# Expert tiles ordered by the batches that begin them, expert weights kept on chip, and work of the next stage placed between the tiles

**Profile.** One profiled execution on the slowest core, in us unless ns is written; L12 is line 12 of the kernel. 1 busy time (PEld: TensorE's weight loads), 2 busy tenths in 40 slices (PEclk: granted clock), 3 DMA queues, 4 the chain that ended last, 5 costly groups with the idle time before them and its releaser, 6 DMA issues.

```text
span 1666.3 us, 32299 instructions
## 1 busy us (share of the span) xinstructions
PE 1229.4 (74%) x8800; PEld 699.5 (42%) x8913; DVE 1150.1 (69%) x3236; ACT 781.9 (47%) x1814; POOL 502.9 (30%) x465
## 2 busy tenths in 40 slices
PE   2588888889887199942467778787878788629993
PEld 1244444445443199941122323232323222219993
DVE  5676786787773566634778788878888788256764
ACT  0155555455555044412256666566666566504441
POOL 3210322322222245532423233424341401224551
PEclk9899999999998599965679999889999999959996
DMA  3321202202200278811220202121211210027885
GB/s 120 106 116 61 89 25 74 92 22 73 92 15 15 90 205 243 247 56 59 65 75 23 80 28 87 43 71 33 81 51 51 62 40 15 14 90 213 244 250 157
DMA packets 114820, 148.79 MB, mean 89 GB/s; under 512 B 17256, under 2 KB 84080, under 8 KB 114525
## 3 DMA queue, kind: packets, MB, share of 16 engines
q1 hardware_dynamic: 85256, 82.75, 15.8%
q10 hardware_dynamic: 20736, 47.49, 10.6%
q0 software_dynamic: 8704, 17.06, 2.9%
HBM read 99.69 MB, written 48.07 MB: 89 GB/s over the span
## 4 chain that ended last, share of the span: by engine, by line
PE 50%; DVE 20%; issue 11%; ACT 9%; DMA 4%; SPq 2%; ACTq 1%; POOL 1%; DVEq 0%; another core or an unknown queue 0%; POOLq 0%
PE ps L1583 8%; PE ps L1422 8%; PE ps L1596 8%; PE ps L1406 7%; PE ps L1388 6%; DVE negmax L1208 5%; ACT shared L698 4%; DMA stacks<-maxparts 2%; PE ps L1448 2%; PE ps L1509 2%; PE ps L1391 1%; SPq L473 1%; PE ps L1409 1%; DVE xn L889 1%; ACT oT L706 1%
## 5 line engine op out<-in xcount | busy, mean ns | idle before, releaser
L1208 DVE TENSOR_REDUCE negmax<-ps 128x1 f32<-128x512 f32 (+3 forms) x864 | 551.1, 662 | 208.7 <-PE ps L1391 113.8
L698 ACT ACTIVATE shared<-ps 128x512 f32<-128x512 f32 (+3 forms) x1024 | 500.7, 519 | 407.7 <-PE ps L1409 211.6
L1388 PE MATMUL ps<-stacks 128*128 128x512 bf16 (+3 forms) x969 | 322.6, 360 | 108.2 <-DVE negmax L1208 67.6
L1406 PE MATMUL ps<-stacks 128*128 128x512 bf16 (+3 forms) x967 | 335.6, 359 | 90.2 <-ACT shared L698 61.4
L1422 PE MATMUL ps<-shared,vones 128*16 128x512 f32 (+3 forms) x2048 | 241.7, 545 | 5.1 <-ACT oT L706 1.6
L1388 PEld LDWEIGHTS ps<-stacks 128*128 128x128 bf16 x1024 | 103.0, 101 | 305.0 <-DVE negmax L1208 204.0
L1406 PEld LDWEIGHTS ps<-stacks 128*128 128x128 bf16 x1024 | 101.5, 100 | 263.1 <-ACT shared L698 198.6
L609 POOL DMA_INDIRECT expert_lists<-rec_out,slots x128 | 126.6, 989 | 243.4 <-DVE rec_out L1174 208.4
L669 POOL DMA_INDIRECT expert_rows<-shared,row_ids x144 | 141.1, 980 | 177.0 <-DVE shared L1330 153.5
L1583 PE MATMUL ps<-shared 128*128 128x128 f32 x1152 | 158.0, 282 | 14.3 <-ACT shared L810 14.3
L815 ACT ACTIVATE shared<-ps,shared 128x128 f32<-128x128 f32 x288 | 89.9, 363 | 164.9 <-PE ps L1583 148.1
(11 more groups left out here) (190 smaller groups left out, 1479.5 us busy)
## 6 DMA issues: line engine op xcount, KB each, us to landing
shared<-in_wstream ACTq DMA_DIRECT2D x144, 322.0 KB
part_blocks<-parts SPq DMA_DIRECT2D x96, 144.0 KB
stacks<-part_blocks SPq DMA_DIRECT2D x64, 216.0 KB
part_blocks<-parts SPq DMA_DIRECT2D x96, 128.0 KB
stacks<-part_blocks SPq DMA_DIRECT2D x64, 192.0 KB
shared<-expert_lists SPq DMA_DIRECT2D x144, 66.0 KB
ystage<-expert_rows SPq DMA_DIRECT2D x16, 256.0 KB, 5.3
shared<-expert_rows SPq DMA_DIRECT2D x16, 256.0 KB
```

Of the source, the lines that this page charges most:

```text
L698: nc.scalar.activation(probs[:, quad % 4, h, 0:w], ps[:, SBANKS + i % EBANKS, 0:w], ACT.Exp, scale=SCALE).then_inc(s["exp_done"], 1)
L1208: nc.vector.tensor_reduce(negmax[:, half, :].rearrange("p (g t q) -> p g t q", g=2, q=NT)[:, g, h0:h0 + nh, q], ps[:, i % SBANKS, 0:nh * w ...
L1388: mm = nc.tensor.matmul(ps[:, i % SBANKS, o:o + w], qstacks[odd][:, first_tile(g) + h, q * P:(q + 1) * P], kstacks[odd][:, first_head(g) + ...
L1406: mm = nc.tensor.matmul(st[:, 0:S - q0], kstacks[odd][:, first_head(g) + h, kt * P:(kt + 1) * P], qstacks[odd][:, first_tile(g) + h, q0:S] ...
```

**Timings so far.**

| what | value |
|---|---|
| time, median of 3 runs | 1668.19 us (1667.23 to 1669.05) |
| the profiled execution, time and span | 1668.29 us and 1666.3 us |
| busy share of the span: PE, DVE, ACT, POOL | 74%, 69%, 47%, 30% |
| PE busy and granted clock, 440 to 700 us | 209.00 of 260.00 us, 0.89 |
| PE busy and granted clock, 700 to 760 us | 27.42 of 60.00 us, 0.69 |
| PE busy and granted clock, 760 to 900 us | 75.40 of 140.00 us, 0.72 |
| mean of a score maximum (L1208, DVE) | 662 ns, 864 of them |
| mean of an exponential of 128x512 or less (L698, ACT) | 519 ns |
| matmuls of attention b's first batch on the chain of waits | L1504 1.26, L1514 2.09 twice, L1526 1.08 four times, L1493 2.07 us |
| share of the chain that ended last | PE 50%, DVE 20%, issue 11%, ACT 9%, DMA 4% |

**Computes.**

```python
x = x + attn_a(layernorm(x))        # causal attention, 16 heads of 8, rotary positions
x = x + ffn(layernorm(x))           # router, then the best 2 of 8 experts for each row
x = x + attn_b(layernorm(x))        # attention with hyperbolic log/exp maps, no causal mask
x = x + ffn(layernorm(x))           # the same experts again

def ffn(x):                                         # 4096 rows
    logits = einsum('tc,ec->te', x, router_w)
    top_w, top_idx = top_k(softmax(logits), 2)      # gates, then normalised to a sum of 1
    h = relu(einsum('tc,efc->tef', x, w1) + b1)     # 128 -> 512, 8 experts
    y = einsum('tef,ecf->tec', h, w2) + b2          # 512 -> 128
    return sum over the two chosen experts of gate * y
```

**Change tried.** An expert's first list tile is now always one of the first 8 tiles; further tiles follow in the order of the batches in which they begin, so that a batch's expert results are complete once about 8 times its number plus 16 tiles are done. The table is computed from the counts after each batch, with small matmuls; the first 8 tiles need no table. The weights of all 8 experts are loaded once per stage, as soon as the last exponentials have ended, and from tile 8 on ScalarE copies a tile's 644 floats per partition into one of four places. In the first expert stage, tiles 16 to 71 are written out one by one, and the preparation of attention b's first two batches (and the norm of the third) is placed between them by the lists in EARLY. In the second one, loads, additions and stores of the results of the first batches stand between the tiles, by LAST.

```diff
-FFN_STEPS = 32
+FFN_STEPS = 14
...
+EARLY_ROUND = 2
+EARLY = {
+    "sp": {("rows", 0): 25, ("rows", 1): 34, ("rows", 2): 46, ("write0", 0): 62, ("write1", 0): 63, ("stack", 0): 65},
+    "pool": {("rows", 0): 22, ("rstd", 0): 24, ("nc", 0): 26, ("rows", 1): 31, ("rstd", 1): 33, ("nc", 1): 35,
+             ("sinh", 0): 37, ("rows", 2): 43, ("rstd", 2): 45, ("nc", 2): 47, ("sinh", 1): 57},
+    "dve": {("rows", 0): 25, ("rstd", 0): 27, ("nc", 0): 29, ("ln", 0): 31, ("proj0", 0): 35, ("proj1", 0): 36,
+            ("rows", 1): 34, ("rstd", 1): 36, ("nc", 1): 38, ("ln", 1): 40, ("square", 0): 38, ("root", 0): 41,
+            ("sinh", 0): 43, ("vproj", 0): 53, ("split", 0): 53, ("rows", 2): 46, ("rstd", 2): 48, ("nc", 2): 50,
+            ("proj0", 1): 55, ("proj1", 1): 56, ("ln", 2): 57, ("square", 1): 58, ("root", 1): 61, ("sinh", 1): 63},
+    "act": {("ln", 0): 30, ("normT", 0): 34, ("square", 0): 37, ("ln", 1): 39, ("root", 0): 40, ("sinh", 0): 42,
+            ("hypT0", 0): 45, ("hypT1", 0): 47, ("hypT2", 0): 49, ("hypT3", 0): 51, ("ln", 2): 52, ("normT", 1): 54,
+            ("square", 1): 57, ("root", 1): 60, ("sinh", 1): 62, ("hypT0", 1): 65, ("hypT1", 1): 67, ("hypT2", 1): 69,
+            ("hypT3", 1): 71},
+    "pe": {("normT", 0): 33, ("proj0", 0): 34, ("proj1", 0): 36, ("hypT0", 0): 44, ("hypT1", 0): 46, ("hypT2", 0): 48,
+           ("hypT3", 0): 50, ("vproj", 0): 52, ("normT", 1): 53, ("proj0", 1): 54, ("proj1", 1): 56, ("hypT0", 1): 64,
+           ("hypT1", 1): 66, ("hypT2", 1): 68, ("hypT3", 1): 70}}
+LAST = {"load": [28, 36, 44, 52, 60, 68], "add": [32, 40, 48, 56, 64], "store": [39, 47, 55, 63, 70]}
+
...
@@ -129,13 +149,14 @@
 
 def prologue_order(ph, eng):
 
-    at = [(PLACE[ph][name] / 2, name) for name in PREP[ph] + PREP_END[ph] + NORM[ph] + ["vcopy0"]]
+    at = [(PLACE[ph][name] / 2, name) for name in (PREP[ph] + NORM[ph] if ph == "a" else []) + ["vcopy0"]]
...
@@ -242,14 +271,19 @@
                                                   **dict(zip(names, shape)))
 
 
-        last_rows = shared[:].rearrange("p (b k t d) -> p b k t d", b=B, k=TOPK, t=NT)
+        last_rows = [stacks_f32[b // 6][:, b % 6 * TOPK * S:(b % 6 + 1) * TOPK * S].rearrange(
+            "p (k t d) -> p k t d", k=TOPK, t=NT) for b in range(B)]
         rec_in = view(0, AHEAD, REC)
-        wbuf = view(AHEAD * REC, AHEAD, WREC)
-        xgT = view(AHEAD * (REC + WREC), 2, P)
-        hidT = view(AHEAD * (REC + WREC) + 2 * P, 2, NF, P)
-        yrow = view(AHEAD * (REC + WREC) + 2 * P + 2 * FF, 4, D)
-        tl = parts[:].rearrange("p j n -> p (j n)").bitcast(F32)[:, 0:4 * TILES * E].rearrange(
-            "p (i n e) -> p i n e", i=4, e=E)
+        wbuf = view(AHEAD * REC, E, WREC)
+        xgT = view(AHEAD * REC + E * WREC, 2, P)
+        yrow = view(AHEAD * REC + E * WREC + 2 * P, 4, D)
+        hidT = [onorm[:], onormT[:].rearrange("p (j n) -> p j n", n=P)]
+
+        wtile = [oT[:].rearrange("p c n -> p (c n)")[:, i * WREC:(i + 1) * WREC] for i in range(3)]
+        wtile.append(shared[:, AHEAD * REC + E * WREC + 2 * P + 4 * D:][:, 0:WREC])
+
+        def weights_of(k, first_round):
+            return wbuf[:, k, :] if first_round else wtile[k % 4]
 
         ps = ctx.enter_context(nc.psum_tensor("ps", [P, 8, 512], F32))
...
+        def batch_written(eng, n, c):
+
+
+            for k in range(4):
+                eng.wait_ge(f["scattered"][k], 16 * (n * TILES + min(E * (c + 2), TILES)) // 4)
 
...
@@ -488,59 +535,83 @@
                     write_parts(ph, b + 2, False, (1, 2))
 
             def attention(ph):
+                if ph == "a":
+                    write_parts(ph, 0, True)
+                    stack(ph, 0, 0, 0, True)
+                    stack(ph, 0, 0, 1, True)
+                    write_parts(ph, 1, False)
+                max_rows(ph, 0, 0, 0)
                 if ph == "b":
-                    load_rows(0, True)
-                    load_rows(1, False)
-                write_parts(ph, 0, True)
-                stack(ph, 0, 0, 0, True)
-                stack(ph, 0, 0, 1, True)
-                if ph == "b":
-                    load_rows(2, False)
-                write_parts(ph, 1, False)
-                max_rows(ph, 0, 0, 0)
+                    write_parts(ph, 1, False)
+                    stack(ph, 1, 1, 0, True)
+                    stack(ph, 1, 1, 1, True)
                 if ph == "a":
                     later_loads()
+                else:
+                    batch_written(sp, 0, B - 1)
+                    empty_lists()
                 run_batches(sp, ph, batch)
 
             def experts(n):
                 r0 = n * ROUNDS
+                sp.wait_ge(att["ab"[n]]["scattered"], B * NT * TOPK * 16)
+
+                def load(i, k, slot):
+                    sp.dma_start(rec_in[:, k, :], list_dram[ds(slot, P), :]).then_inc(f["loaded"][k], 16)
+
+                def next_load(i, k):
+                    slot = sp.value_load(tile_tab[0:1, 1, ds(ROUND * i + k, 1)], min_val=0, max_val=NO_LIST)
+                    sp.wait_ge(f["y_copied"], ROUND * (i + r0 - 1) + k + 1)
+                    load(i, k, slot)
+
+                for k in range(ROUND):
+                    load(0, k, LIST * k)
                 sp.wait_ge(f["table"], n + 1)
-                sp.wait_ge(att["ab"[n]]["scattered"], B * NT * TOPK * 16)
-
...
+            def load_last(c):
+                batch_written(sp, 1, c)
+                if c > 1:
+                    sp.wait_ge(last["combined"], c - 1)
+                for k in range(TOPK):
+                    sp.dma_start(last_rows[c][:, k, :, :],
+                                 y_dram[c * S + k * TOK:(c + 1) * S + k * TOK, :].rearrange(
+                                     "(t p) d -> p t d", p=P)).then_inc(last_loaded[c % 2], 16)
+
+            def store(c):
+                sp.wait_ge(last["combined"], c + 1)
+                sp.dma_start(out[c * S:(c + 1) * S, :].rearrange("(t p) d -> p t d", p=P),
+                             x[:, c * NT:(c + 1) * NT, :]).then_inc(last["stored"], 16)
 
...
@@ -670,11 +730,25 @@
                         y_dram[:, :], IndirectOffsetOnAxis(row_ids[:, k % 4:k % 4 + 1], 0), yrow[:, k % 4, :], None,
                         bounds_check=TOPK * TOK - 1, oob_is_err=False).then_inc(f["scattered"][k % 4], 16)
 
-                with pool.Fori(0, ROUNDS) as i:
+                with pool.Fori(0, EARLY_ROUND if n == 0 else ROUNDS) as i:
                     for k in range(ROUND):
                         scatter(i, k)
+                for tile in range(ROUND * EARLY_ROUND, TILES if n == 0 else 0):
+                    scatter(*divmod(tile, ROUND))
+                    for name, c in early_at("pool", tile):
+                        if name == "rows":
+                            add_expert_rows(c)
+                        if name == "rstd":
+                            rstd_of("b", 0, c, "norm_var", "norm_rstd")
...
-                    side(ph, name, -2)
-                side(ph, "vproj", -1)
+                if ph == "a":
+                    for name in PREP[ph] + PREP_END[ph]:
+                        side(ph, name, -2, start=True)
+                    side(ph, "vproj", -1)
                 for kind, name in prologue_order(ph, "act"):
                     if kind == "side":
                         side(ph, name, -1, start=name == "vcopy0")
+                if ph == "b":
+                    batch_written(act, 0, B - 1)
                 run_batches(act, ph, batch)
                 copy_out(ph, B - 1, GROUPS - 1)
+
+                for k in range(E):
+                    act.dma_start(wbuf[:, k, :],
+                                  a["wstream"][k * P:(k + 1) * P, :]).then_inc(f["weights"], 16)
...
+                def expert(i, k):
+                    return act.value_load(tile_tab[0:1, 0, ds(ROUND * i + k, 1)], min_val=0, max_val=E - 1)
+
+                def copy_weights(i, k):
+
+                    e = expert(i, k)
+                    act.wait_ge(f["y_copied"], ROUND * (i + r0) + k - 3)
+                    nc.scalar.copy(wtile[k % 4], flat[:, ds(e * WREC, WREC)]).then_inc(f["w1_copied"], 1)
+
+                flat = wbuf.rearrange("p e n -> p (e n)")
+
                 def rows(i, k):
                     act.wait_ge(f["xT_ready"], ROUND * (i + r0) + k + 1)
-                    nc.scalar.copy(xgT[:, k % 2, :], misc[:, 0:P]).then_inc(f["xT_copied"], 1)
-
-                def relu(i, k):
+                    nc.scalar.copy(xgT[:, k % 2, :], post_bank[:, 0:P]).then_inc(f["xT_copied"], 1)
+
+                def relu(i, k, first_round=False):
                     act.wait_ge(f["h_ready0"], ROUND * (i + r0) + k + 1)
                     for j in range(2):
-                        ins = nc.scalar.activation(hidT[:, k % 2, j, :], ps[:, 2 * (k % 2), j * P:(j + 1) * P],
-                                                   ACT.Relu, bias=wbuf[:, k, W_B1 + j:W_B1 + j + 1])
```

(216 more changed lines are left out.)

198 lines of the change are left out of this document (94 added, 104 removed).

**After the run.** Faster: a run takes 5.4% less time than it did.

The kernel takes 1577.65 us (median of 4 runs, 1575.81 to 1580.8) against 1668.13 us before, a ratio of 0.946 (95% interval 0.9434 to 0.9485): 90.5 us less. The profiled execution has a span of 1575.3 us, before 1666.3 us.

A forecast was written before the change was run, and what follows sets the result against it. TensorE was taken to pace the expert stages at 1.90 us a tile, a chain of short steps their borders. Removed 92, 16 and 14, together 122 us; added 35, 26 and 3, in all 64: 58 faster, 1610 us, range 1575 to 1642.

The forecast's parts named there:

- What leaves the border between the first expert stage and attention b: Border before attention b's first exponentials: of 119 us, 33 score maxima and the transfers stay, about 27 us; 92 us saved.
- The waits before the first tiles: Last ranks to first tile, 32 us: without the table ahead of the first eight tiles 8 us less, twice, 16.
- The caution that the list scatters would then end the wait: Wait before the first tile: with the table gone from it, the list scatters end it; estimated saving 8 us each.
- The tail from the last tile to the end: Last tile's end to end of span, 27.5 us: with three batches' results left to read about 13; 14 us saved.
- The early pieces of attention b in the first stage: Two batches' preparation between TensorE's tiles: some 22 us of matmuls plus waits of five in-order engines; 35 us added.
- the term for ScalarE: ScalarE's weight copy in each tile: 2.2 to 2.25 us a tile without overlap; taken as 0.2 us on 128 tiles, 26 added.
- The additions between the last tiles: Additions to x placed between the last tiles: 3 us added.
- That fewer bytes gain nothing: Weight loads of the expert tiles: loading fewer bytes gains nothing, as the tiles waited for TensorE.

**Why the prediction was right in its way and 32 us off in its size.**

The kernel became 90.5 us faster (1668.13 to 1577.65 us); 58 us were forecast, to 1610, with a range down to 1575, so that the result lies only 2.7 us inside the range.

The main cause of the gain is that attention b's first two batches are prepared between the expert tiles and no longer alone at the border. With that one part undone the kernel took 1637.09 us, 59.4 us more than after the change, and the border from the last tile to the first exponential score went from 24.5 back to 120.5 us. The other 31 us come from the shorter waits before the first tiles (6.4 and 8.9 us), the shorter tail (14.9 us) and a stop of TensorE that is gone (about 4 us in each expert stage, below), less some 4 us that attention a and b and 4 us that the additions between the last tiles cost; these are read from the traces and were not undone one by one.

Point by point:

- What leaves the border between the first expert stage and attention b: 92 us were forecast, from 119 us less 33 maxima at 0.66 us and the transfers. Right: 94.8 us, and the 24.5 us that are left are 32 maxima in 19.1 us and the transfer behind them.
- The waits before the first tiles: 16 us together, measured 15.3. The caution that the list scatters would then end the wait was right for the second stage: the chain shows the last scatter (2.27 us) and the load behind it. Ahead of the first stage the table of the tiles ended the wait after all, as VectorE could begin it only when GpSimd had finished its list scatters and one value for attention b: the first multiplication came 5.7 us after the last scatter had landed, against 2.8 us in the second stage.
- The tail from the last tile to the end: 14 us, measured 14.9. Right.
- The early pieces of attention b in the first stage: 35 us, of which 22 were matmuls. The sum was right and its parts were not: the stage takes 175.0 us with them and 139.9 without, 35 more, but the added matmuls are busy only 12.0 us there. Their groups in the stage (busy us, mean ns of one, then the idle time before them):

```profile
L1653 PE MATMUL ps<-const,hyp 128*72 128x128 f32 x32 | 5.3, 292 | 6.7 <-DVE hyp L1083 6.7
L1641 PE MATMUL ps<-wb,xnT 128*128 128x256 f32 x16 | 4.3, 392 | 2.1 <-ACT xnT L822 2.1
L1631 PE MATMUL ps<-const,xn 128*128 128x128 f32 x8 | 1.3, 280 | 1.3 <-DVE vstage L1135 1.3
L1620 PE MATMUL ps<-wb,xnT 128*128 128x128 f32 x8 | 1.1, 275 | 0.0
```

  The granted clock is 0.98 in this stretch, nearly all at 2.4 GHz, and was 0.57 in the border of before, mostly at 1.2 GHz: four transposes (L1526 before, L1653 after) took 1.08 us there and take 0.44 us at 742.50 us. The rest is in-order engines waiting for one another: TensorE's waits in the stage come to 18.7 us, against 0.8 without the pieces. After the longest, 5.4 us ahead of a transpose that needs VectorE's `hyp`, the granted clock was 0.50 from 728 to 734 us.
- The step that failed is the term for ScalarE, which now copies a tile's weights on chip, "I take 0.2 us more on 128 tiles, 26". It measured about nothing: with the early pieces undone, the first stage has the copies alone between its tiles and takes 139.9 us, 4.2 us less than before; and when the copies are taken away from the kernel after and the weights are loaded again, the second stage takes only 3.5 us less. The prediction put the 0.89 us between the rows' copy and the old transfer, the copy and the relu one behind the other, 2.2 us or more (0.89, 0.65 and 0.62 add up to 2.16). In the trace the copy takes 0.73 us, longer than the 0.65 assumed, yet it begins 0.74 us after the rows' copy and the relu begins before the copy's recorded end, which makes 1.90 us, TensorE's own pace. And that was not the limit: a further copy of 0.31 us for each tile, 20 us in a stage, lengthened the second stage by 2.1 us and the first by 1.0, which the total does not show (1576.52 us), as the wait ahead of the copies shrank from 0.48 to 0.29 us. The 0.89 us was a time from issue to issue with idle time in it, and not a cost that adds.
- The stop that the sum did not know of: before, TensorE stood still once in each stage ahead of the last round of tiles, here until 708.05 us (chain of waits of the kernel before: start us, us, what):

```profile
705.07 0.91 PE ps L1596 x8
...
708.05 1.26 PE ps L1583 x8
709.52 1.71 PE ps L1596 x8
711.23 1.50 PE ps L1583 x8
```

  ScalarE had to issue a weight load behind VectorE's last gate before it came to the relu. The stop was 2.09 us; after it the granted clock fell to 0.50 from 710 to 712 us, so that a group of multiplications took up to 1.71 us in place of 0.89. The same stands at 1622.75 us in the second stage (2.10 us). In the kernel after ScalarE issues no loads there, and the stop is gone: about 4 us a stage. It is gone too where the weights are loaded again, tile by tile (second stage 140.1 us), so it came from the place of those loads and not from loading as such.
- The additions between the last tiles, 3 us: about right. The comparison of the second stages (143.6 us after, 144.1 before) hides them behind the stop that is gone. With the copies alone a stage takes 139.9 us, with copies and additions 143.6. The additions without the copies took 140.1 us, so it is the two together that cost; this compares a first stage with a second one and was not tried by itself.
- That fewer bytes gain nothing was right for the total (1578.16 us with the weights loaded for every tile), but not for the reason alone that tiles wait for TensorE: 6.8 us gained in the first stage and 3.5 us lost in the second nearly cancel.

The 26 us for ScalarE that never came, some 8 us for the two stops and 3 us more at the border, less 3.6 us that attention a and b took longer, account for the 32 us within about 1 us.

The Trainium skill, "ScalarE: Activation LUTs", section "What ACT_TABLE_LOAD costs", says that back-to-back activations overlap by about 93 ns. The trace agrees: the relu begins at 1473.75 us while the copy before it is recorded from 1473.11 for 0.73 us, 0.09 us of overlap, here between a copy and an activation.

**What to carry to other kernels.**

Look for the border where one chain of short steps on five engines runs alone at a low clock, and move what it prepares under a stage that one engine fills; here 96 us there cost 35 us of the stage that took them in. Give the work an order first in which its inputs are complete early, as the tiles were sorted by the batches that begin them. And do not add up the gaps of an engine that waits for another: a gap in front of an idle engine's instruction may shrink when the engine is busy, so price the busy times and their overlap, or add a dummy instruction and see.

**What the runs showed of the hardware that was not expected.**

A gap that the profile calls "issue" is not a fixed price: ahead of ScalarE's copies, where the expert number is read, it was 0.48 us, and 0.29 us once a copy of 0.31 us more stood in each tile; from 1430 to 1560 us these gaps came to 32.8 us in the one kernel and 21.5 us in the other.

VectorE's gate multiplication, 0.29 us as a rule, took 1.62 us where GpSimd's addition of the expert rows ran. The timeline of the first stage shows both (start us, us, engine, line):

```profile
625.76 1.62 DVE L1432 TENSOR_SCALAR shared<-shared 128x128 f32<-128x128 f32 x1
...
626.00 1.29 POOL L643 TENSOR_TENSOR x<-x,ystage 128x512 f32<-128x512 f32 x1
```

It ends at 627.38 us, 0.09 us after the addition's end at 627.29. The Trainium skill, "SBUF — State Buffer", section "Who interferes with whom", names one pair of ports to this memory that VectorE and GpSimd share under an exclusive lock, as the only place where engines hinder each other; the durations here agree with that. In their records the multiplication starts 0.24 us ahead of the addition and still ends behind it, so, if the lock is the cause, the start of a record does not tell who held the port. No run took the addition away.
